# The first quarter of Wv is loaded from ScalarE's DMA queue instead of SyncE's

**Profiler page.** The page is one execution under the profiler, slowest core; times in us unless marked ns, Lnnn a source line. Parts: engine busy times, 40 slices in busy tenths (PEclk is TensorE's granted clock), DMA queues, the critical chain, the costliest instruction groups (busy, mean ns, idle before and its releaser), DMA issues.

```text
span 231.7 us, 3379 instructions; the slowest of 8 cores (228.6 to 231.7 us)
## 1 busy us (share of the span) xinstructions
PE 223.4 (96%) x978; PEld 182.6 (79%) x978; DVE 159.5 (69%) x294; ACT 113.0 (49%) x198; POOL 4.0 (2%) x20
## 2 busy tenths in 40 slices
PE   7699999989999999999999999999999999999994
PEld 7485788868888878887888888778888888888884
DVE  0686796789786677778997653899820799972255
ACT  3213949463643746555235359636314999402200
POOL 1000000000003100000000000000000000000000
PEclk9999999999999999999999999999999999999999
DMA  5999948496033030304303403403100900000013
GB/s 99 298 316 341 331 128 343 135 307 201 11 124 110 30 136 1 136 3 137 104 32 136 137 22 115 139 11 126 48 0 20 330 15 1 0 3 0 0 45 136
DMA packets 9617, 26.68 MB, mean 115 GB/s; under 512 B 896, under 2 KB 1152, under 8 KB 8960
## 3 DMA queue, kind: packets, MB, share of 16 engines
q1 hardware_dynamic: 9456, 25.43, 33.2%
q10 hardware_dynamic: 144, 1.05, 1.5%
HBM read 24.38 MB, written 2.10 MB: 114 GB/s over the span
## 4 chain that ended last, share of the span: by engine, by line
PE 71%; ACT 9%; DVE 8%; issue 6%; DMA 4%; ACTq 0%; SPq 0%; DVEq 0%
PE ps L338 41%; PE ps L476 19%; PE ps L357 5%; PE ps L402 3%; DMA fold_whole<-wvo 3%; DMA gu_whole<-wgu 2%; PE ps L383 2%; DVE gu_lo L653 2%; PE ps L345 1%; DVE gated_whole L862 1%; ACT gu_hi L523 1%; DVE down_lo L653 1%; ACT xr_hi L523 1%; ACT fold_out L523 1%; ACT silu L619 1%
## 5 line engine op out<-in xcount | busy, mean ns | idle before, releaser
L338 PE MATMUL ps<-xt_own,gu_hi 128*128 128x512 f32 x256 | 79.3, 391 | 0.9 <-DVE gu_lo L653 0.8
L338 PEld LDWEIGHTS ps<-xt_own,gu_hi 128*128 128x128 f32 x256 | 47.7, 188 | 11.9 <-issue 2.1
L338 PE MATMUL ps<-xt_own,gu_lo 128*128 128x512 f32 x128 | 49.9, 390 | 0.0
L523 ACT ACTIVATE gated_hi<-gated_whole 128x512 fp32r<-128x512 f32 x16 | 10.1, 633 | 44.4 <-DVE gated_whole L862 40.0
L653 DVE TENSOR_TENSOR gu_lo<-gu_whole,gu_hi 128x512 fp32r<-128x512 f32 x32 | 21.6, 688 | 10.0 <-ACT gu_hi L523 9.9
L338 PEld LDWEIGHTS ps<-xt_own,gu_lo 128*128 128x128 f32 x128 | 24.0, 188 | 5.0
L338 PE MATMUL ps<-down_hi,gated_hi 128*128 128x512 f32 x64 | 25.1, 392 | 0.5 <-DVE gated_lo L653 0.5
L338 PE MATMUL ps<-down_hi,gated_lo 128*128 128x512 f32 x64 | 24.9, 390 | 0.0
L338 PE MATMUL ps<-down_lo,gated_hi 128*128 128x512 f32 x64 | 24.9, 389 | 0.0
L476 PE MATMUL ps<-p_hi,xn_hi 128*128 128x512 f32 x64 | 24.9, 389 | 0.0
L476 PE MATMUL ps<-p_lo,xn_hi 128*128 128x512 f32 x64 | 24.9, 389 | 0.0
(11 more groups left out here) (112 smaller groups left out, 323.4 us busy)
## 6 DMA issues: line engine op xcount, KB each, us to landing
gu_whole<-wgu SPq DMA_DIRECT2D x16, 512.0 KB, 3.7
down_whole<-wdown SPq DMA_DIRECT2D x16, 256.0 KB, 2.7
xn_whole<-x SPq DMA_DIRECT2D x3, 1024.0 KB, 7.8
xr_whole<-xt SPq DMA_DIRECT2D x2, 1024.0 KB, 18.1
fold_whole<-wvo SPq DMA_DIRECT2D x3, 512.0 KB, 8.4
xn_whole<-x SPq DMA_DIRECT2D x4, 256.0 KB, 8.8
fold_scratch<-fold_out SPq DMA_DIRECT2D x1, 1024.0 KB, 4.3
xr_whole<-xt ACTq DMA_DIRECT2D x1, 1024.0 KB, 5.7
```

Of the source, the lines that this page charges most:

```text
L338: ins = mm(dst, stat(a), mov(b), start=(first and i == 0), stop=(last and i == 2))
L523: return nc.scalar.activation(dst, src, ACT.Copy)
```

**Old kernel.**

| | before |
|---|---|
| time, median of 3 (lowest to highest) | 233.42 us (233.01 to 249.33) |
| profiled execution, its own time | 233.24 us |
| span of the profile, slowest core (core 7) | 231.7 us |
| spans of the 8 cores | 228.6 to 231.7 us |
| busy on core 7: PE, DVE, ACT | 223.4, 159.5, 113.0 us |
| DMA share of core 7, 0 to 6, 6 to 8 us | 0.53, 0.99 |
| Wv part 0 on core 7, issue to landing | 5.9 us, issued at 1.49 us |

**Computes.**

```python
def attn(x, Wq, Wk, Wv, Wo):                      # x: (2, 2048, 512), 16 heads
    qf, kf = x @ Wq.T, x @ Wk.T                   # rank 64
    scores = einsum('hr,bir,bjr->bhij', ones, qf, kf)   # the same for every head
    attn = softmax(scores)
    v = (x @ Wv.T).reshape(b, s, 16, 32).transpose(0, 2, 1, 3)
    out = einsum('bhij,bhjd->bhid', attn, v).transpose(0, 2, 1, 3).reshape(b, s, 512)
    return out @ Wo.T

def ffn(x, w_gate, w_up, w_down):                 # hidden size 2048
    return (silu(x @ w_gate.T) * (x @ w_up.T)) @ w_down.T

xn = layernorm(x)
out = x + attn(xn) * silu(ffn(xn))
```

**Modification.** One transfer, rows 0 to 127 of Wv (128 partitions x 512 float32, 256 KB), is issued by ScalarE as its first instruction. SyncE's other transfers keep their order, and each waiting engine keeps its waits.

```diff
@@ block.sync
             sp.dma_start(fold_whole[:, 0, WO], wvo[0, :, WO]).then_inc(wvo_loaded[0], 16)
-            sp.dma_start(fold_whole[:, 0, WV], wvo[0, :, WV]).then_inc(wv_first_loaded, 16)
             for j in range(1, KD - 1):
                 load_wvo(j)
@@ block.scalar
+            act.dma_start(fold_whole[:, 0, WV], wvo[0, :, WV]).then_inc(wv_first_loaded, 16)
             act.wait_ge(const_ready, 2)
             nc.scalar.activation(std[:, 0:1], ones_square[:, 0:1], ACT.Sqrt, bias=eps_col[:, 0:1]).then_inc(std_ready, 1)
```

**Outcome.** Change in run time: +6.7%.

| | before | changed |
|---|---|---|
| time of the first measurement, median (lowest to highest), 6 runs each | 233.44 us (232.49 to 249.33) | 248.75 us (248.46 to 249.09) |
| ratio of that measurement | | 1.067, 95% interval 1.063 to 1.072 |
| profiled execution: time, span of its slowest core | 233.24 us, 231.7 us | 248.46 us, 246.9 us |
| two later measurements, runs in which all cores kept their clock: medians | 233.38 us (10 runs), 232.91 us (21 runs) | 231.87 us (3 runs), 232.01 us (12 runs) |
| ratios of those two | | 0.995 (0.991 to 1.000), 0.996 (0.994 to 0.998) |

The time moved the way that was not forecast in the first measurement, by 15 us, and the way that was forecast in the other two, by about 1 us.

A forecast was written before the change was run, and what follows sets the result against it. The late landing of Wv part 0 was taken to bound core 7, the slowest; of 2.0 us removed there, 1.2 us would reach the metric: 233.4 - 1.2 = 232.2 us, with a range of 231.2 to 233.7.

The forecast's parts named there:

- nothing is added but one issue on ScalarE: Cost side of the change: only one issue on an idle ScalarE, ahead of its table load, is added.
- its worst case: Start of the kernel: evenly shared queues delay Wo and parts 1 and 2, splits finish half a microsecond later, 233.9 us.
- Wv part 0 would land near 5 us on every core: First loads: issued about 0.4 us earlier beside Wo, the transfer lands near 5 us; the fold starts at about 6.0.
- The prediction's way to the other side: First loads: Wo and parts 1 and 2 land later by as much as Wv lands sooner, giving 233.9 us.
- 2.0 us would go on the slowest core: Fold start on core 7: TensorE goes from warm-up into the fold at about 6.0 instead of 8.04 us.
- 1.2 us of it reach the metric: Whole kernel: of the 2.0 us taken off core 7, at most 1.2 us shorten the time, to 232.2 us.
- The bound of 1.2 us: Slowest core's gain, 231.7 - 230.5 us: early cores 4 and 6 lose their head start at the feed-forward weights.
- the issue on ScalarE costs nothing: Start of ScalarE: the added issue falls on an idle engine, ahead of its table load, with no cost counted.

**Why the prediction was right and wrong.**

**The main cause of the measured 248.75 us is TensorE's clock, not the load.** In all six runs one or two pairs of cores had their clock granted at 0.81 of full, in the profiled run from 14.8 to 173.6 us. The same 978 matmuls then took 240.8 us, and 222.3 us in a later execution in which all cores kept their clock; the slowest core spanned 246.9 and 229.6 us. That the change brings the lowered clock isn't shown: the kernel before has it too, in 18 of 73 runs, and in the three measurements with both kernels it came in 13 of 28 runs of the changed kernel and 13 of 48 of the kernel before, one by one in 6 of 6 and 2 of 6, 7 of 10 and 9 of 19, 0 of 12 and 2 of 23. In the runs without it the changed kernel took 231.9 and 232.0 us in the median, the one of before 233.4 and 232.9.

The Trainium skill, "TensorE: Matmul & The Clock Gate", Part 1, "Seeing it yourself", tells of a peak-current limiter which takes a die to 13/16 of the clock within about 5 to 20 us of a third core's dense matmuls, for as long as the load lasts. The trace agrees on the level (0.81) and on the onset (14.8 us after the start, 7.5 us after the third core of that die began its fold), and differs on the rest: cores 6 and 7, on the same die as 4 and 5, kept 1.00 and 0.99, and the clock came back at 173.6 us while TensorE still had over 63.7 us of matmuls to run. The measurement decides.

**That nothing is added but one issue on ScalarE (wrong).** The prediction took 1.2 us off the 233.4 us of before and added nothing; its worst case was 233.9 us, by transfers that shift half a microsecond. That both kernels would be measured at the same clock was taken for granted: a loss of clock on a pair of cores was in none of its terms, though one of the three times of before was 249.33 us. That is the step that failed, and what it left out measured 18.5 us more of busy TensorE on the slowest core. The spread of before was there to be read, and a chance for it belonged in the forecast.

**That Wv part 0 would land near 5 us on every core (wrong).** It landed before 5 us on one core of each pair and later on the other. In the profiled run of the first measurement VectorE took it on cores 0 to 7 at 6.3, 4.6, 4.7, 6.2, 6.7, 4.6, 4.4 and 7.3 us, and before at 5.0, 6.7, 6.9, 4.4, 4.5, 6.8, 4.4 and 7.5. The second queue didn't make the two cores of a pair equal, and Wo, which had landed in 2.6 to 3.2 us on cores 4 to 7, took 3.0 to 4.8 us there. The prediction's way to the other side, that Wo and the parts behind it land later, came true for Wo alone: in an execution of the changed kernel in which all cores kept their clock it reached ScalarE 1.2 us later on the mean of the eight cores, but the next part 1.1 us earlier. The Trainium skill, "HBM Reference", "Specifications (TRN2)", has the two cores of a domain share its bandwidth; the trace shows such an early and a late one in every pair, and no run with one of them idle tells whether that is the reason.

**That 2.0 us would go on the slowest core, and 1.2 us of it reach the metric (wrong in its first term, near in the sum by luck).** The slowest core of before started the fold at 8.0 us; the late cores of the changed kernel start it at 6.8 to 7.9 us in its first profile, so 0.1 to 1.2 us go there and not 2.0. Nor does a late start alone make the first transpose late: in the same execution of before, core 2 began the fold at 7.5 us at the 2.4 GHz level (four matmuls in 1.15 us) and came to the first transpose at 18.8 us, as early as the early cores, while core 7 began at the 1.2 GHz level (2.04 us) and came to it at 21.6. The bound of 1.2 us came from two cores of before that began the fold early and still spanned 230.2 and 230.5 us, as they waited 2.0 to 2.1 us for the low halves of the feed-forward weights. In the execution of the changed kernel in which all cores kept their clock the four early cores wait 0.8 us there and span 226.9 to 228.0 us; in an execution on another chip one early core waits 2.5 us and is the slowest, at 230.1 us. So such a loss does occur, but 230.5 us isn't a floor. Most of the gain comes behind the fold's start: on the mean of the eight cores that start came 0.3 us earlier (6.55 and 6.28 us), Wv part 2 reached VectorE's copy 0.9 us earlier, the first transpose 0.9 us earlier (19.47 and 18.52 us), and the span was 1.95 us shorter. Which wait gives the other 1.0 us isn't shown, and the first transpose alone doesn't tell the time: without the warm-up the changed kernel makes it at 19.26 us on the mean, in both of its profiles, and takes 231.9 and 232.3 us in the median all the same. Over all runs at full clock the gain was 0.9 to 1.5 us in the medians, ratios of 0.996 and 0.995. The predicted 232.2 us lies beside these medians of 231.9 and 232.0 us.

**That the issue on ScalarE costs nothing (right).** It took 0.41 us from 1.06 us on, and the table load began 0.2 us later; ScalarE then waited 2.5 us or more for Wo on the late cores. But its place matters: with the same issue put behind the table load and the first activation, at 3.05 us, the transfer took 8.2 to 9.6 us on the eight cores, and the kernel 239.5 and 240.0 us.

**What doesn't set off the lowered clock, and what stays open.** Twenty warm-up matmuls on the old loads, with every core dense at full clock from 8.7 us at the latest, had it in one run of ten. Twenty on the changed loads, with no gap before the fold, had it in four of ten, and the issue at 3.05 us, with the fold at 12 us or later, in three of five. The kernel before, with all loads on SyncE, had it in 18 of 73 runs, and without any warm-up in one of twelve. So a dense start isn't enough, and neither the gap ahead of the fold, nor a warm TensorE before it, nor the second queue is needed. The share differs between three measurements, each on another chip (2 of 23, 5 of 25 and 9 of 19 for the same kernel). Whether the change raises it where it is frequent (6 of 6 against 2 of 6, 7 of 10 against 9 of 19) stays open; the third comparison, 0 of 12 against 2 of 23, leans the other way. Without warm-up, with either kernel's loads, it came in 1 of 28 runs, but only on the two chips where it is rarer, so a help of leaving it out isn't shown either.

**What to carry to other kernels.**

Look at the granted clock of every core before you explain a time: a median of six can be wholly made of a lowered clock, and a change of 0.4% is then found only among the runs, and the cores, that kept it. A transfer that gates the first work is to be issued before the others of its size, also on a queue of its own: issued 2 us later, with more than 1 MB issued ahead of it on the other queue, it took 8.6 instead of 5.2 us on one core. Don't count the wait that an early load is to end as its gain: here a wait of 2.0 us was to go, the load came 0.3 us earlier on the mean of the cores, and the Wo load beside it 1.2 us later.

**What the runs showed of the hardware that wasn't expected.**

- The lowered clock comes in pairs of cores: 0 and 1, 2 and 3, 4 and 5, 6 and 7. Every run at the lowered clock whose cores are listed has it on both cores of such a pair. In one execution of the kernel before, cores 4 to 7 had mean clocks of 0.81 to 0.82 and it took 262.0 us.
- Of two cores of a pair, one had its first 256 KB of Wv 1.5 to 3.1 us before the other, in both kernels, and which one changes: core 4 before, core 5 after the change.
- The ten warm-up matmuls don't pay with the changed loads: the ratio to the kernel before was 0.996 (0.994 to 0.997) without them and 0.996 (0.994 to 0.998) with them on the same chip. They end at 6.0 us at the latest, the fold starts at 5.3 to 7.6 us.
- The granted clock of the profile doesn't always show the low level at the start: one core of the changed kernel reads 1.00 from 8 to 10 us while its matmuls take 2.05 us for four, as against 1.08 us later; one core with the issue at 3.05 us reads 0.50 from 12 to 16 us, with 2.05 us for four.
